# Attention layer on one core: long projection jobs split over two steps, turns of y and h moved to a bank of the maxima, prologue reordered

## What was changed

- The jobs `proj`, `vproj` and the first `outp` are split: half A (the first of the two contraction passes, or the first 256 tokens) runs in one step and half Z in the next. The bank is read after Z. `proj 3` and the second `outp` stay whole.
- The turns of y and of h are no longer jobs. Behind the job of six steps they are written into `mx_ps[0][:, 0, :]`, one of the banks of the maxima, once that step's first max reduction has left it; the next `max_quad` waits until VectorE (y) or ScalarE (h) has read it.
- For h, ScalarE makes `h_lin` first, and the tanh reads `h_lin` from SBUF instead of PSUM.
- In the prologue the first parts of q and k come ahead of the silu on VectorE, the condition is turned at step 8 instead of 4, the embedding goes to `pv_ps` and is read behind the first step's maxima, and GpSimd presets `q_rows` in two parts, the second one later.
- GpSimd takes the root for y earlier, and parts of projection 0 ahead of the scaling of y. Several positions of statistics and late jobs on VectorE move by a step.

```diff
@@ -68,26 +68,33 @@
-JOBS = [
-    ("proj", 3, 0), ("yturn", 3, -1), ("xturn", 0, 1), ("xturn", 1, 1),
-    ("proj", 0, 1), ("hturn", 0, -1), ("vproj", 0, 1), ("yturn", 0, 0),
-    ("proj", 1, 1), ("hturn", 1, -1), ("vproj", 1, 1), ("yturn", 1, 0),
-    ("proj", 2, 1), ("outp", 0, -1), ("outp", 1, -1), ("yturn", 2, 0),
-]
-FIRST_JOBS = {1: 2, 2: 3, 3: 4, 5: 6, 6: 8, 7: 10, 8: 12}
+A, Z, AZ = (0,), (1,), (0, 1)
+JOBS = {
+    0: ("proj", 3, 0, AZ), 1: ("xturn", 0, 1, AZ), 2: ("xturn", 1, 1, AZ),
+    3: ("proj", 0, 1, A), 4: ("proj", 0, 1, Z), 5: ("vproj", 0, 1, A), 6: ("vproj", 0, 1, Z),
+    7: ("proj", 1, 1, A), 8: ("proj", 1, 1, Z), 9: ("vproj", 1, 1, A), 10: ("vproj", 1, 1, Z),
+    11: ("proj", 2, 1, A), 12: ("proj", 2, 1, Z), 13: ("outp", 0, -1, A), 14: ("outp", 0, -1, Z),
+    15: ("outp", 1, -1, AZ),
+}
+FIRST_JOBS = {1: ("xturn", 0, 1, AZ), 2: ("xturn", 1, 1, AZ), 3: ("proj", 0, 1, AZ), 5: ("vproj", 0, 1, AZ),
+              6: ("proj", 1, 1, AZ), 7: ("vproj", 1, 1, AZ), 8: ("proj", 2, 1, AZ)}
+SIDE = {1: ("yturn", 3, -1), 6: ("yturn", 0, 0), 7: ("hturn", 0, -1), 9: ("hturn", 1, -1),
+        11: ("yturn", 1, 0), 14: ("yturn", 2, 0)}
...
-LATE = {(2, 0): (0, 0), (6, 0): (4, 0), (6, 2): (5, 0), (10, 0): (8, 0), (10, 2): (9, 0), (14, 0): (12, 0)}
-LATE_FIRST = {(8, 0): (8, 0), (14, 1): (12, 0)}
-X_STAT = {(11, 2): (0,), (12, 0): (1,), (12, 2): (2,), (13, 0): (3,), (13, 2): (4,)}
-Y_STAT = {(3, 0): (0,), (3, 2): (1,), (4, 0): (2, 3, 4)}
+LATE = {(1, 2): ("proj", 3, 0), (6, 0): ("proj", 0, 1), (8, 2): ("hturn", 0, -1), (10, 0): ("proj", 1, 1),
+        (11, 0): ("hturn", 1, -1), (14, 0): ("proj", 2, 1)}
+LATE_FIRST = {(8, 0): ("proj", 1, 1), (14, 1): ("proj", 2, 1)}
+X_STAT = {(11, 2): (0,), (12, 2): (1,), (13, 0): (2,), (13, 2): (3,), (14, 2): (4,)}
+Y_STAT = {(3, 0): (0,), (3, 2): (1,), (4, 0): (2,), (4, 2): (3,), (5, 0): (4,)}
...
-TURN_STEP = 4
+TURN_STEP = 8
...
@@ -308,6 +318,7 @@
         now_ready = sem("now_ready")
         mod_ready = sem("mod_ready")
         h_lin_ready = sem("h_lin_ready")
+        h_tanh_ready = sem("h_tanh_ready")
         h_ready = sem("h_ready")
...
             if isinstance(b, int) and b == -1:
                 return {7: (xt_ready, 1), 8: (mask_col_ready, 1)}.get(t)
+            if 0 not in job_at(b, t)[3]:
+                return None
             for back in range(t - 1, t - STEPS, -1):
                 if isinstance(b, int) and b == 0 and back < 0:
                     return None
                 job = job_at(b, back)
-                if job:
-                    return emptied(*job)
+                if job and 1 in job[3]:
+                    return emptied(*job[0:3])
             return None
...
                 for j in range(PAIRS):
                     wait(pe, max_done, PAIRS * (STEPS * mb + step - 1) + j + 1)
+                    if j == 0 and side_at(b, t - 1):
+                        wait(pe, *emptied(*side_at(b, t - 1)))
...
@@ -484,6 +500,9 @@
                 g, c = t // CH, t % CH
                 if c == 0:
+                    if isinstance(b, int) and b == 0 and g == 0:
+                        pe.wait_ge(setup_done, 1)
                     pe.wait_ge(v_ready, NG * b + g + 1)
                     wait(pe, yt_ready, NG * b + g)
...
@@ -516,11 +535,8 @@
             def job(t, b):
                 if not job_at(b, t):
                     return
-                kind, i, d = job_at(b, t)
+                kind, i, d, halves = job_at(b, t)
                 ps, freed = job_bank(kind, i, b), bank_freed(t, b)
-                if isinstance(b, int) and b == 0 and t == 0:
-                    pe.wait_ge(setup_done, 1)
                 if freed:
                     wait(pe, *freed)
@@ -529,12 +545,12 @@
                     if isinstance(d, int) and d == 0 and i == 0:
                         pe.wait_ge(weights_loaded, WEIGHT_DMAS * 16)
                     pe.wait_ge(xt_ready, KD * (d + 1))
-                    for k in range(KD):
+                    for k in halves:
...
-                    for c in range(2):
+                    for c in halves:
...
@@ -544,24 +560,43 @@
                     pe.wait_ge(x_norm_ready, CH * (d + 1))
                     for c in range(CH):
                         mm = pe.transpose(ps[:, c * P:(c + 1) * P], x_norm[:, c, i * P:(i + 1) * P], ident[:, :])
...
                     pe.wait_ge(h_ready, KD * (d + 1))
-                    for c in range(2):
+                    for c in halves:
                         tok = (2 * i + c) * P
                         for k in range(KD):
                             mm = pe.matmul(ps[:, c * D:(c + 1) * D], h_t[:, k, tok:tok + P], w_o[:, k, :],
                                            start=(k == 0), stop=(k == KD - 1))
+                if 1 in halves:
+                    mm.then_inc(turned[kind], 1)
+            def side(t, b):
+                if not side_at(b, t):
+                    return
+                kind, i, d = side_at(b, t)
+                ps = mx_ps[0][:, 0, :]
+                if isinstance(b, int):
+                    for back in range(t - 1, t - STEPS, -1):
+                        if side_at(b, back):
+                            wait(pe, *emptied(*side_at(b, back)))
+                            break
+                ahead = t + MAX_LEAD
+                mb, step = (b, ahead) if ahead < STEPS else (b + 1, ahead - STEPS)
+                if not exists(mb):
+                    mb, step = B - 1, STEPS - 1
+                pe.wait_ge(max_done, PAIRS * (STEPS * mb + step) + 1)
+                if kind == "yturn":
+                    pe.wait_ge(yt_ready, NG * d + i + 1)
+                    for c in range(CH):
+                        mm = pe.transpose(ps[:, c * P:(c + 1) * P], y_t[:, c * P:(c + 1) * P], ident[:, :])
+                else:
+                    pe.wait_ge(y_norm_ready, CH * (d + 1))
+                    for c in range(CH):
+                        mm = pe.transpose(ps[:, c * P:(c + 1) * P], y_norm[:, c, i * P:(i + 1) * P], ident[:, :])
...
-                    if isinstance(b, int) and b == -1 and t + MAX_LEAD >= STEPS:
-                        keep_warm(pv_ps, WARM_MAX)
+                    if isinstance(b, int) and b == -1 and STEPS - MAX_LEAD <= t < STEPS - 1:
+                        keep_warm(st_ps[1], WARM_MAX)
                     st_unit(b, t, 2)
                     st_unit(b, t, 3)
                     job(t, b)
+                    side(t, b)
...
-                elif kind == "hturn" and half == 1:
-                    act.activation(h_lin[:, i, :], ps, ACT.Identity, bias=mod_now[:, 1, i:i + 1],
-                                   scale=mod_now[:, 0, i:i + 1]).then_inc(h_lin_ready, 1)
...
-                elif kind == "hturn":
+            def read_side(b, t, half):
+                if not side_at(b, t) or side_at(b, t)[0] != "hturn":
+                    return
+                _, i, d = side_at(b, t)
+                if half == 0:
                     act.wait_ge(turned["hturn"], KD * d + i + 1)
                     act.wait_ge(mod_ready, d + 1)
                     wait(act, h_ready, KD * d)
-                    act.activation(h_tanh[:, i, :], ps, ACT.Tanh, bias=mod_now[:, 1, i:i + 1],
-                                   scale=mod_now[:, 0, i:i + 1])
+                    act.activation(h_lin[:, i, :], mx_ps[0][:, 0, :], ACT.Identity, bias=mod_now[:, 1, i:i + 1],
+                                   scale=mod_now[:, 0, i:i + 1]).then_inc(h_lin_ready, 1)
+                else:
+                    act.wait_ge(h_lin_ready, KD * d + i + 1)
+                    act.activation(h_tanh[:, i, :], h_lin[:, i, :], ACT.Tanh).then_inc(h_tanh_ready, 1)
...
@@ -678,11 +720,13 @@
                     exp_unit(b, t, 0)
                     exp_unit(b, t, 1)
                     read_job(b, t - 1, 1)
+                    read_side(b, t - 1, 1)
                     if t % CH == 0:
                         yt_copy(b, t)
                     exp_unit(b, t, 2)
                     exp_unit(b, t, 3)
                     read_job(b, t, 0)
+                    read_side(b, t, 0)
...
@@ -734,9 +781,6 @@
                                          ).then_inc(setup_chain, 1)
                 dve.wait_ge(setup_chain, 6)
                 dve.tensor_scalar(cond_silu[:, :], cond_tanh[:, :], 0.5, None, ALU.mult).then_inc(silu_ready, 1)
-                dve.wait_ge(mask_turned, 1)
-                dve.tensor_copy(mask_col[:, :, :], st_ps[0][:, 0:CH * B].rearrange("p (c b) -> p c b", b=B)
-                                ).then_inc(mask_col_ready, 1)
...
-                if not job_at(b, t):
-                    return
-                kind, i, d = job_at(b, t)
-                ps = job_ps
-                if kind == "yturn":
-                    by_head = ps[:, :].rearrange("p (c h w) -> p c h w", h=GH, w=VW)
+                if side_at(b, t) and side_at(b, t)[0] == "yturn":
+                    _, i, d = side_at(b, t)
```

(95 more changed lines are left out.)

2 lines of the change are left out of this document (removed).

## The computation

```python
B, T, D, H, TE = (8, 512, 256, 16, 512)      # as the inputs have them
xn = layer_norm(x, norm_w, norm_b)
q = (xn @ q_w + q_b).reshape(B, T, H, -1)
k = (xn @ k_w + k_b).reshape(B, T, H, -1)
att = jnp.einsum('bnhl,bmhl->bnmh', q, k)
att = att + (1.0 - mask) * -1000000.0
att = jax.nn.softmax(att, axis=2)
v = ((xn @ v_w + v_b) * src_mask[:, :, None]).reshape(B, T, H, -1)
y = jnp.einsum('bnmh,bmhl->bnhl', att, v).reshape(B, T, D)
e = jax.nn.silu(emb) @ emb_w + emb_b
scale, shift = jnp.split(e[:, None, :], 2, axis=2)
h = layer_norm(y, sb_norm_w, sb_norm_b) * (1.0 + scale) + shift
out = x + jax.nn.silu(h) @ out_w + out_b
```

## Baseline

| what | value |
|---|---|
| time, median of 3 runs | 563.47 us (563.24 to 563.88) |
| the profiled execution: its time, its span | 564.25 us, 562.5 us |
| busy: TensorE, VectorE, ScalarE, GpSimd | 524.0, 416.9, 371.4, 194.2 us |
| granted TensorE clock, mean | 0.997 |
| one batch, from a turn of the maxima to the same one a batch later | 242.27 to 306.11: 63.84 us |
| TensorE, start of a job's eight matmuls to the score matmul behind them | 259.73 to 261.45: 1.72 us |
| four transposes: first start to last end, mean of one | 0.60 us, 0.276 us, so one starts every (0.60 - 0.276) / 3 = 0.11 us, four take 0.44 us |
| max reduction, mean of one | 1220 ns, 256 of them |
| exponential, mean of one (overlapping its neighbour) | 597 ns, 512 of them; idle before them 101.2 us, 98.2 of it ended by score matmuls |
| first score matmul | 43.33 us |
| wait of the first job of batch 0 for the embedding's factors | 0.64 us |

### Profiler output for the unedited kernel

The page is one execution under the profiler, slowest core; times in us unless marked ns, Lnnn a source line. Parts: engine busy times, 40 slices in busy tenths (PEclk is TensorE's granted clock), DMA queues, the critical chain, the costliest instruction groups (busy, mean ns, idle before and its releaser), DMA issues.

```text
span 562.5 us, 10004 instructions
## 1 busy us (share of the span) xinstructions
PE 524.0 (93%) x2845; PEld 194.7 (35%) x2848; DVE 416.9 (74%) x661; ACT 371.4 (66%) x674; POOL 194.2 (35%) x237
## 2 busy tenths in 40 slices
PE   7888999999999999999999999999999999988886
PEld 3452223233343334333343233433342333422243
DVE  7588667787788778787787777877687867878425
ACT  2205776677757877577766877577766877667851
POOL 7244112443342512334333422425233422224003
PEclk9899999999999999999999999999999999999999
DMA  5632332433324332433424333333325323241021
GB/s 135 215 116 86 105 121 79 120 97 108 113 61 152 105 121 78 130 114 98 113 74 150 98 117 88 105 124 103 111 82 155 93 79 95 88 132 47 1 76 38
DMA packets 55050, 57.95 MB, mean 103 GB/s; under 512 B 12376, under 2 KB 42200, under 8 KB 55024
## 3 DMA queue, kind: packets, MB, share of 16 engines
q1 hardware_dynamic: 54480, 56.84, 34.0%
q10 hardware_dynamic: 544, 0.79, 0.5%
HBM read 36.35 MB, written 21.00 MB: 102 GB/s over the span
## 4 chain that ended last, share of the span: by engine, by line
PE 74%; DVE 11%; issue 7%; ACT 5%; DMA 1%; POOL 0%; ACTq 0%; POOLq 0%; DVEq 0%; SPq 0%
PE pv_ps L492 22%; PE st_ps L476 16%; PE mx_ps L450 11%; PE job_ps L533 9%; DVE negmax L776 8%; ACT probs L608 5%; PE job_ps L540 5%; PE job_ps L563 4%; PE mx_ps L460 1%; PE pv_ps L397 1%; PE job_ps L551 1%; DMA x_in<-in_x 1%; PE mx_ps L533 1%; PE mx_ps L540 0%; PE job_ps L424 0%
## 5 line engine op out<-in xcount | busy, mean ns | idle before, releaser
L776 DVE TENSOR_REDUCE negmax<-mx_ps 128x2 f32<-128x1024 f32 x256 | 301.4, 1220 | 106.9 <-PE mx_ps L450 106.3
L608 ACT ACTIVATE probs<-st_ps 128x512 f32<-128x512 f32 x512 | 277.9, 597 | 101.2 <-PE st_ps L476 98.2
L476 PE MATMUL st_ps<-q_rows,k_rows 115*128 115x512 bf16 x512 | 166.5, 384 | 14.1 <-ACT probs L608 6.0
L492 PE MATMUL pv_ps<-probs,v_rows 128*32 128x512 f32 x1024 | 136.4, 605 | 0.5 <-ACT probs L608 0.5
L1024 POOL TENSOR_TENSOR qk_rest<-qk_full,qk_parts 128x512 f32<-128x512 f32 x31 | 35.9, 1157 | 202.5 <-ACT qk_parts L620 202.5
L476 PEld LDWEIGHTS st_ps<-q_rows,k_rows 115*128 115x128 bf16 x512 | 39.5, 97 | 127.6 <-ACT probs L608 84.4
L450 PE MATMUL mx_ps<-k_rows,q_rows 51*128 51x512 bf16 x512 | 80.0, 381 | 2.0 <-DVE negmax L776 1.1
L533 PE MATMUL job_ps<-x_norm_t,w_qk 128*128 128x512 f32 x116 | 54.7, 593 | 0.6 <-DVE mod_half L763 0.6
L450 PEld LDWEIGHTS mx_ps<-k_rows,q_rows 51*128 51x128 bf16 x512 | 16.5, 94 | 109.4 <-issue 65.5
L1033 POOL TENSOR_TENSOR qk_parts<-qk_rest,qk_parts 128x512 bf16<-128x512 f32 x31 | 35.9, 1158 | 46.8 <-DVE qk_parts L851 38.9
L631 ACT ACTIVATE qk_full<-job_ps,qkb_col 128x512 f32<-128x512 f32 x29 | 19.9, 687 | 25.9 <-PE job_ps L533 25.9
(11 more groups left out here) (112 smaller groups left out, 400.1 us busy)
## 6 DMA issues: line engine op xcount, KB each, us to landing
qk_dram<-qk_parts SPq DMA_DIRECT2D x128, 128.0 KB
q_rows<-qk_dram SPq DMA_DIRECT2D x124, 96.0 KB
k_rows<-qk_dram SPq DMA_DIRECT2D x124, 96.0 KB
x_in<-in_x SPq DMA_DIRECT2D x16, 256.0 KB, 2.9
x_res<-in_x SPq DMA_DIRECT2D x8, 512.0 KB, 4.0
out<-out_sb SPq DMA_DIRECT2D x16, 256.0 KB, 2.6
w_e<-in_L_cond_emb_w SPq DMA_DIRECT2D x1, 1024.0 KB, 5.9
k_rows<-mask_dram SPq DMA_DIRECT2D x64, 6.0 KB
```

The costliest lines, as they stand in the source:

```text
L476: pe.matmul(st_ps[u % ST_BANKS][:, :], k_rows[0:ROWS_ALL, g, h, c * P:(c + 1) * P], q_rows[0:ROWS_ALL, g, h, :], start=True, stop=True).th ...
L492: mm = pe.matmul(pv_ps[VW * h:VW * (h + 1), :], v_rows[:, c, g * GH + h, :], probs[:, t % P_SLOTS, h, :], start=(c == 0), stop=(c == CH - ...
L608: act.activation(probs[:, t % P_SLOTS, h, :], st_ps[u % ST_BANKS][:, :], ACT.Exp).then_inc(exp_done, 1)
L776: dve.tensor_reduce(by_pair[:, :, j, c], mx_ps[j][:, :, :], AXIS_X, ALU.max, negate=True).then_inc(max_done, 1)
```

## Timing with the edit

The kernel now needs 2.5% less time.

The changed kernel takes 549.33 us (median of 4 runs, 549.22 to 549.82) against 563.67 us of the kernel before: ratio 0.9748, 95% interval 0.9733 to 0.9764. The profiled execution took 549.22 us with a span of 547.5 us.

A forecast was written before the change was run, and what follows sets the result against it. It took a loop of quad, score pair, two exponentials and weighted sum, about 3.4 us per step, as the floor. From 563.5 us it took 21 (batches) and 2 (prologue): 540.5, predicted as 541 us, range 531 to 555.

The forecast's parts named there:

- borrowed bank: Middle batches: VectorE has y out 3.43 us after the quad, TensorE returns at about 3.8 us, so nearly no wait.
- The strongest case on the other side: Bank readings enter the loop of the maxima: six turns cost 0.6 us each, about 567 us; slower was given 0.07.
- The steps of a batch: Middle batch: sixteen steps, six long jobs halved, sum to 60.7 us, 3.1 us less than before.
- four kinds of steps: Per batch: four steps at 4.08 us, two at 4.23, four at 3.85 and six at 3.42.
- Seven batches: The seven batches that prepare a next one: 3.1 us less each, taken as 21 us together.
- The prologue: Before the batches: the 3.0 us silu wait and the embedding's wait go away, taken as 2 us off.

## Afterwards

### Why the kernel became faster, and by less than forecast

**Main cause of the gain.** The kernel went from 563.67 to 549.33 us because six long jobs per batch, each 1.72 us of TensorE in one step, were spread over two steps. (A step is taken here from one quad of max matmuls to the next.) A step lasts at least 3.42 us however little it holds, since its second pair of score matmuls has to wait for the exponentials of this step. It lasts 4.08 us where it ends in a turn of the maxima: VectorE's two reductions end 2.9 us after the quad, the turn waits for them, and the next quad comes 1.2 us behind the turn. All work of TensorE but the job is 2.51 us, so a step with four transposes left about 0.5 us unused and a step with a whole job took 4.23 us. With half a job (0.86 us) a step takes 3.42 us. With only the halves undone and everything else of the change kept, the kernel took 579.63 us, 30 us more, and a middle batch 65.65 us instead of 61.47; of these 4.2 us, 0.8 came with waits of turns that then stood in steps without a job, and 3.4 were the lengths of the steps. A step emptied in that way, without job or turn, still took 3.42 us, with 0.47 us of waiting for ScalarE in it. What GpSimd's earlier root and the moved statistics on VectorE give by themselves was not measured; they stayed in place in that run.

**What the borrowed bank does.** The forecast held that turning y and h in a bank of the maxima costs nearly no wait. That was right where half a job goes ahead of the turn: VectorE was out of the bank with y 3.43 us after the quad, TensorE came back at 3.81 us, and for h at 3.80 us, both without a wait. By itself the borrowed bank was no gain in the one arrangement tried: with whole jobs, each in the step of its second half, the kernel was 2.8% slower than before. It is what makes room for the halves, since the turns need no step of their own and the job bank can stay occupied across two steps. The strongest case on the other side, a loss of 0.6 us at each of the six turns, did not happen; with the halves undone, though, a wait of 0.60 us did appear where a turn followed no job, because the first max reduction had not left the bank yet. The last batch prepares no next one, so its turns stand in steps without jobs: from its second to its third turn of the maxima, with the turns of h in between, it took 15.48 us, as long as a middle batch does, where the kernel before took 14.34 us. These 1.14 us, 0.39 us more ahead of its first turn and 0.46 us less behind the last one make the 1.1 us which the last batch lost.

**The steps of a batch.** The forecast summed a batch to 60.7 us, 3.1 us less than before; it came to 61.47 us, 2.4 less. Its four kinds of steps were right: an ordinary one 3.42 us, half a job and a turn of y or h 3.81 us (3.85 in the forecast, though its own terms, 2.51 + 0.86 + 0.44, give 3.81), one ending in a turn of the maxima 4.08 us, and one with a whole job 4.23 us. What it had put at nothing was the other work that ScalarE and VectorE do in two of these steps. Step 8 took 3.78 us and not 3.42, because ScalarE put the tanh of h and the copy of `y_t` between two exponentials; step 14 took 4.15 us and not 3.85, because VectorE's moments of x stood ahead of the reading of y. With the tanh left out and the moments moved, the two steps took 3.42 and 3.81 us, the batch 60.77 us and the kernel 544.68 us. Steps 2 and 11 were longer by another 0.13 and 0.08 us, whose cause was not looked for, and steps 6 and 7 shorter by 0.09 us together.

**Seven batches.** The forecast took 3.1 us from each of seven batches and called it 21 us (7 x 3.1 is 21.7). Measured were 16.2 us: five middle ones gave 2.3 to 2.5 us each, the second, which the old kernel also ran faster than the middle ones (62.76 against 63.84 us), 1.9 us, and the one that starts the pipeline 2.4 us (3.1 us with the prologue of before put back).

**The prologue.** This step of the forecast failed: 2 us were expected from an earlier silu, earlier first parts of q and k and a later reading of the embedding. The wait of 3.00 us for the silu went away. The wait of 0.64 us for the embedding was only moved: in two other executions of this prologue, one of them with more warming matmuls, the first weighted sum waits 0.59 and 0.60 us for the same factors. Above all, the waits were not on the path. The first maxima need rows of k that make a round trip by DMA; VectorE began on the first parts at 14.81 us instead of 16.48, but the DMAs that bring the rows back were issued at 21.85 us (21.70 before), and the first maxima started at 27.30 us instead of 27.79. TensorE now waited there in one piece, 4.34 us, and the granted clock fell to 0.50 (1.2 GHz) between 30 and 31 us. In this execution it was 0.50 again from 45 to 48 us, where four matmuls of the first projection took 3.15 us instead of 1.98. (The kernel before had a slow stretch as well, 0.77 from 16 to 20 us behind its 3.00 us gap, but the projections that it slowed were done at 25.7 us, before the first rows landed.) The first turn of the maxima came at 38.5 us, 0.2 us later than before. With the whole prologue of before put back and the new batches kept, the kernel took 548.17 us, so the new prologue costs about 1.2 us.

With more warming matmuls in the gap the clock stayed at 1.00 behind it. The first batch then ended (the turn of the maxima a batch behind the first one) at 96.65 us, against 97.51 us in an execution of the unfilled prologue in which TensorE had started equally late; the time of the kernel, 548.71 us, is lower by less than the intervals can tell apart. The slow stretch from 45 to 48 us was absent in both of these executions, so it does not hang on the gap alone, and its cause stays open. What bounds the round trip of the first rows stayed open too: when 1280 KB of weight loads were moved behind it, the DMAs that bring the rows back were issued 1.95 us earlier and then landed 1.4 us later beside those loads.

**The sum.** Forecast 541 us with a range of 531 to 555, measured 549.33 us, a gain of 14.3 us where 22.5 were forecast: -16.2 us in the batches instead of -21, +1.1 in the last batch instead of 0, and +0.2 up to the first turn of the maxima instead of -2 (by the spans of the two profiled executions, -15.0 us together).

### What to carry to other kernels

Where steps of a software pipeline have a least length, set by a loop through other engines, work is free up to that length and costs in full above it: measure the emptiest and the fullest step from start to start of the same instruction, and cut the large pieces so that all steps come out near the least. A buffer borrowed from the loop itself is then a matter of two dates, when its owner is out of it and when it wants it back, and every instruction that an engine has queued ahead of the reading moves the first of them. A wait that is removed ahead of a longer one only joins it, and the gap that is left can cost TensorE its clock just ahead of the work that sets the pace, as it did here behind 4.34 us of idling.

### What the runs showed of the hardware

VectorE's conversions were much slower while GpSimd wrote its presets. In the kernel before, timeline of the prologue:

```profile
9.07 2.02 POOL L987 MEMSET q_rows<- 32x2048 f32 x1 [0.52 <-DVE x_norm L797]
...
9.37 1.99 DVE L720 CAST mask_parts<-mask_bias 8x512 bf16<-8x512 f32 x1
```

In the changed kernel, whose GpSimd is idle at the first of these and busy with a preset at the second:

```profile
9.27 0.41 DVE L764 CAST mask_parts<-mask_bias 8x512 bf16<-8x512 f32 x1
...
16.75 1.81 POOL L1028 MEMSET q_rows<- 96x2048 f32 x1 [8.30 <-DVE qk_parts L792]
...
17.31 1.52 DVE L783 TENSOR_SCALAR cond_silu<-cond_tanh 8x512 f32<-8x512 f32 x1
```

The same cast of 8x512 took 1.99 us beside a memset of GpSimd and 0.41 us without; the scaling that makes the silu took 0.42 us before, beside nothing, and 1.52 us now. The Trainium skill's page "SBUF — State Buffer", section "Who interferes with whom", says that copies, casts and tensor_scalar of VectorE can run in modes with two ports, in which they compete with GpSimd for a pair of ports that the two engines share. It also says that whichever of the two starts first holds the pair for its whole instruction, while the other waits. The traces agree: in both cases GpSimd's memset had started first, and VectorE's instruction ended just behind it (11.36 against 11.09 us, 18.83 against 18.56 us). This had not been in the forecast. The three casts of the mask took 1.99 + 1.27 + 1.27 us before and 0.41 + 0.42 + 0.41 us after, and VectorE was then idle for 2.70 us until the first part of q and k came from ScalarE, at 14.81 us instead of 16.48. By these numbers, not by a run of its own, it was the later presets on GpSimd more than the order on VectorE that brought the first parts forward: the silu's own instructions, 0.67 + 0.42 us unhindered, would have fitted into those 2.70 us.
